# Four neighbouring rows per partition in a two-layer graph kernel on one core

**Profile.** One profiled execution on the slowest core, in us unless ns is written; L12 is line 12 of the kernel. 1 busy time (PEld: TensorE's weight loads), 2 busy tenths in 40 slices (PEclk: granted clock), 3 DMA queues, 4 the chain that ended last, 5 costly groups with the idle time before them and its releaser, 6 DMA issues.

```text
span 1950.2 us, 15165 instructions
## 1 busy us (share of the span) xinstructions
PE 1810.7 (93%) x4959; PEld 903.7 (46%) x4959; DVE 1692.3 (87%) x1903; ACT 1670.0 (86%) x1379; POOL 76.5 (4%) x126
## 2 busy tenths in 40 slices
PE   6877779798999898999999999999999999999995
PEld 3423324343444343444444444444444566666663
DVE  6998999999998999998989998999994687877787
ACT  8999999999999999999999999999992465555554
POOL 0000000000000000000000000000000000000001
PEclk9999989899999999999999999999999999999997
DMA  8555556676767666666666575666757999999993
GB/s 348 194 181 192 195 208 234 222 272 238 295 252 270 218 261 237 232 255 256 243 236 251 209 260 205 240 248 222 260 220 260 332 365 365 359 384 371 372 347 115
DMA packets 76063, 508.32 MB, mean 261 GB/s; under 512 B 9312, under 2 KB 10208, under 8 KB 18016
## 3 DMA queue, kind: packets, MB, share of 16 engines
q1 hardware_dynamic: 66240, 475.49, 65.4%
q0 software_dynamic: 9760, 31.99, 4.7%
HBM read 491.45 MB, written 15.99 MB: 260 GB/s over the span
## 4 chain that ended last, share of the span: by engine, by line
PE 43%; ACT 31%; DVE 13%; issue 12%; DMA 0%; SPq 0%; ACTq 0%; DVEq 0%; POOL 0%
PE acc L899 16%; ACT wt L418 10%; ACT wt L430 10%; ACT wt L424 8%; PE acc L993 7%; PE acc L928 7%; PE acc L940 3%; DVE wt L610 3%; PE acc L983 3%; DVE pair_lo L791 3%; PE acc L985 3%; PE acc L984 3%; DVE wt L604 2%; ACT pair_hi L494 1%; DMA pair<-in_adj 0%
## 5 line engine op out<-in xcount | busy, mean ns | idle before, releaser
L899 PE MATMUL acc<-wt,msg 128*128 128x512 f32 x2048 | 943.9, 609 | 97.3 <-DVE wt L610 97.3
L604 DVE SCALAR_TENSOR_TENSOR wt<-pair,wt 128x2048 f32<-128x2048 f32 x256 | 586.1, 2289 | 106.3 <-ACT wt L424 103.8
L899 PEld LDWEIGHTS acc<-wt,msg 128*128 128x128 f32 x2048 | 390.8, 195 | 602.4 <-issue 478.9
L610 DVE SCALAR_TENSOR_TENSOR wt<-pair,wt 128x2048 f32<-128x2048 f32 x256 | 584.7, 2284 | 0.0
L418 ACT ACTIVATE wt<-pair 128x2048 f32<-128x2048 f32 x256 | 485.3, 1896 | 9.3 <-PE acc L899 8.2
L424 ACT ACTIVATE wt<-wt 128x2048 f32<-128x2048 f32 x256 | 488.2, 1907 | 5.3
L430 ACT ACTIVATE wt<-wt 128x2048 f32<-128x2048 f32 x256 | 485.0, 1895 | 0.0
L791 DVE TENSOR_TENSOR pair_lo<-pair,pair_hi 128x1024 fp32r<-128x1024 f32 x174 | 210.1, 1219 | 76.7 <-ACT pair_hi L494 75.5
L928 PE MATMUL acc<-pair,tan 128*128 128x512 f32 x504 | 226.6, 592 | 0.0
L993 PE MATMUL acc<-pair,tan 128*128 128x512 f32 x440 | 196.2, 592 | 0.0
L494 ACT ACTIVATE pair_hi<-pair 128x1024 fp32r<-128x1024 f32 x174 | 174.8, 1048 | 16.3 <-PE acc L985 13.7
(11 more groups left out here) (156 smaller groups left out, 740.0 us busy)
## 6 DMA issues: line engine op xcount, KB each, us to landing
pair<-in_adj SPq DMA_DIRECT2D x398, 1024.0 KB, 5.6
other<-in_adj SPq DMA_DIRECT2D x51, 1024.0 KB, 6.9
early_sums<-part POOLq DMA_DIRECT2D x29, 256.0 KB, 5.5
part<-early_sums POOLq DMA_DIRECT2D x29, 256.0 KB, 6.7
x_in<-in_x_cols POOLq DMA_DIRECT2D x16, 256.0 KB, 5.8
tan<-in_x_cols SPq DMA_DIRECT2D x4, 1024.0 KB, 13.4
x_rows<-row POOLq DMA_DIRECT2D x16, 256.0 KB, 3.3
x_in<-x_rows POOLq DMA_DIRECT2D x16, 256.0 KB, 6.3
```

The lines of the kernel that those rows point to most:

```text
L604: v.scalar_tensor_tensor(buf, pair[b % NA][:, :, :], 0.5, buf, ALU.subtract, ALU.mult).then_inc(z_ready, 1)
L610: v.scalar_tensor_tensor(buf, pair[b % NA][:, :, :], 1.0, buf, ALU.is_lt, ALU.mult).then_inc(w_ready, 1)
L899: last = mm(acc0[odd][:, :], msg[:, b, t, :], wt[b % NX][:, t, :], start=(b == 0 and t == 0), stop=(b == NB - 1 and t == T - 1))
```

**Timings so far.**

- median of the timed runs: 1951.65 us
- the profiled execution's span: 1950.2 us
- TensorE busy: 1810.7 us, 93%
- VectorE, ScalarE busy: 87%, 86%
- GpSimd busy: 76.5 us, 4%
- TensorE busy in 1560 to 1900 us: 336.7 of 340 us
- granted clock of TensorE in 1560 to 1900 us: 1.00
- DMA share in 100 to 1500 us: 0.64
- DMA share in 1560 to 1900 us: 0.97
- moved over the span: 508.32 MB, 260 GB/s

**Reference program.**

```python
# layer 0
msg = x @ W + B
sens = exp(-(1 / adj - 1) ** 2 / 0.5)
x1 = layernorm(x + where(adj < 1, sens, 0) @ msg)
# layer 1: hyperbolic linear map, then the same matrix again
tan = logmap0(proj(mobius_add(proj(mobius_matvec(w1, x1)), proj(expmap0(b1)))))
y = proj(expmap0(relu(logmap0(proj(expmap0(adj @ tan))))))
out = layernorm(x1 + y)
```

**Change tried.** A row block's tile [128, 4, 128] held rows p, 128 + p, 256 + p and 384 + p in partition p. It now holds rows 4p to 4p + 3, so the four rows of 512 B that a partition stores or loads are neighbours in DRAM. The columns of `x` and both the rows and columns inside each block of `adj` are reordered to match before the launch; shapes of all arrays and tiles stay.

```diff
-    x1_blocks = x1_dram.rearrange("(n t p) f -> n p t f", t=T, p=P)
-    out_blocks = out.rearrange("(n t p) f -> n p t f", t=T, p=P)
+    x1_blocks = x1_dram.rearrange("(n p t) f -> n p t f", t=T, p=P)
+    out_blocks = out.rearrange("(n p t) f -> n p t f", t=T, p=P)
...
-        "x_cols": x.T,
+        "x_cols": x.reshape(NB, P, T, P).transpose(3, 0, 2, 1).reshape(P, N),
...
-        "adj": adj.reshape(NB, BLK, NB, T, P).transpose(0, 2, 4, 3, 1),
+        "adj": adj.reshape(NB, P, T, NB, P, T).transpose(0, 3, 4, 5, 2, 1).reshape(NB, NB, P, T, BLK),
```

**Effect.** The kernel after took 1956.29 us (median of 14 runs, 1951.26 to 1957.37) against 1952.33 us for the kernel before on the same chip (14 runs, 1946.66 to 1954.22).

A forecast was written before the change was run, and what follows sets the result against it. The prediction took TensorE to pace the late stage. Savings of 0.2 to 3 us from 1951.65 us, likely below 1, led to a forecast of 1950.5 us, between 1944 and 1956 us.

The forecast's parts named there:

- The forecast that the stage would not care: Last quarter: TensorE, not the 97% busy DMA, paces it; shorter row transfers save at most 2.8 us even if DMA-bound.
- the excess: Last quarter: software queue's 27.5 us against 24.7 us at the hardware queue's rate, 2.8 us in 340 us.
- The gain at the end: Last output store: issue falls from 756 to 549 ns, 0.2 us, and perhaps as much again in its landing.
- The step that failed: Kernel's end: only the last output's issue lies on the path, saving 0.2 us and perhaps as much in its landing.
- The rival that was priced: Late rows: row bursts delay adjacency loads, 0.7 us in each of 16, some 11 us, 1962 us; slower by over 0.5%: 0.04.

**Why the prediction was wrong in direction, and where it was right.**

**The main cause of the outcome.** The kernel became 3.7 us slower (ratio 1.0019 [1.0011, 1.0027]) because the DRAIN with which GpSimd ends the program grew from 0.96 to 4.39 us, by 3.43 us. It stands behind the last store's landing and all engines wait for it; the profiled spans differ by the same 3.43 us. With the last store issued by SyncE in place of GpSimd, the same layout took 1950.9 us, 2 us under the kernel before, though the DRAIN was still 4.31 us long: it then ran beside the last row block's small steps.

**Why the DRAIN grew.** Over twelve kernels its length was 65 ns and 81.6 ns for each of a number of GpSimd's last transfers: 11 of 122 before, 53 after. With sixteen transfers more in the new layout it was 69 and 5.70 us, with one transfer fewer 52 and 4.31 us. The traces suggest what sets the number: GpSimd works off its earlier transfers in pauses ahead of some issues, and the DRAIN does what is left. The pauses are there: in the kernel before by 1.7 us beyond the usual 0.28 us ahead of the 74th, and by 0.15, 0.2 and 0.97 us ahead of the 113th, 115th and 116th; in the kernel after only once, by 1.3 us ahead of the 114th. Take a "run" as a contiguous stretch in DRAM, and count for each transfer its runs and 16 more. In all twelve kernels the first pause comes where this count would pass one limit, somewhere between 16,272 and 16,416 (16,384 lies there). Wherever a kernel has this one pause alone, 69 transfers are worked off by the end of it, and the DRAIN has the rest: 122 - 69 = 53. The kernel before has so many runs (34,048 against 15,616) that it reaches the limit again at the 113th issue; by the 116th it has worked off 111, and 11 are left.

On this reading the new layout moved part of a bookkeeping that had run beside other work to the very end. It would also explain why changing only the scratch rows (21,760 runs) or only the output (27,904) cost the whole 3.43 us each: either leaves a single pause. Breaking the scratch rows up into 256 B runs (44,288 in all) brought the pauses back late in the kernel, the DRAIN to 1.21 us and the time to 1953.5 us, ratio to before 1.0002 [0.9993, 1.0011], with the outputs still in 2 KB runs. That the DRAIN follows the runs is shown by these kernels; the limit is a fit made afterwards, and that the pauses are a clearing of GpSimd's list of transfers is argued, not shown. Why the first pause leaves just 69 done, whether ahead of the 74th, the 98th or the 114th issue, stays open.

**The forecast that the stage would not care: right.** The prediction said that TensorE, not the DMA, paces the late stage, so shorter row transfers buy nothing there. After the change TensorE's longest sum of waits in 1560 to 1900 us was 2.9 us in the same place, and the software queue's share of the DMA was 8.1% as before. Two slips in the working change nothing. The 24.7 us that it worked out for the software queue at the other queue's rate are 24.6, so the excess is 2.9 us and not 2.8. And in the wider window that it read, 1520 to 1945 us, 2.9 us isn't TensorE's longest wait: there is one of 3.8 us, once, also for VectorE. With the DRAIN hidden in both layouts they took 1950.9 and 1951.6 us, intervals overlapping.

**The gain at the end: right in size, and given back at once.** The prediction gave 0.2 us for the last issue and about as much for its landing. From the last issue's start to the end of the wait for it the time fell from 2.73 to 2.30 us, 0.43 us. It is real, and eight times smaller than what follows it.

**The step that failed.** "On the path to the end lies one issue, the last output's": the sum had 0.2 us less for that issue, as much again for its landing, and ended there; what follows the landing was put at nothing, and it grew by 3.43 us. The trace of before had a gap there that could be read: last issue at 1946.11 us, 2.7 us to its landing, span's end at 1950.2 us, so 1.4 us were filled by something the sum didn't name. The trace's records name it: 0.96 us of DRAIN, and the rest branches and semaphores. Naming it would have widened the range upward; it would not have given the 4.39 us, since no row of before shows that length. The time that was forecast, 1950.5 us within 1944 to 1956 us, was missed by 0.3 us at the upper end, and the time went up where a small gain was summed. The 0.3 us say little, since the kernel before itself came out 0.7 us higher in 14 executions than in the three that the forecast started from; the wrong sign is the failure. That the time would stay within 0.5% held (0.19%), in part by luck: the term that the sum lacked is small beside 1950 us.

**The rival that was priced did not come.** It had longer bursts of row traffic delay the adjacency loads, 11 us in all. No wait for such a load is in the late stage after the change, and the median landing of these loads there went from 7.3 to 6.9 us.

**What to carry to other kernels.**

The sum of a change near the end must run to the end of the span, not to the last landing: subtract the last issue's start and its landing from the span, and ask what fills the rest. Where GpSimd issues many transfers, its closing DRAIN can cost several microseconds, and by a number of transfers that a mere change of layout shifts; let a hardware queue issue the last transfer, so that GpSimd is done earlier and the DRAIN runs beside other work. Look also for GpSimd's pauses ahead of its issues: by the reading above, work that was done there, beside other engines, can land at the end when the transfers become simpler. Making off-path transfers more regular bought nothing here, and even the 2 us gained came from the issuer, not from the layout.

**What the runs showed of the hardware that was not expected.**

- GpSimd's DRAIN at the end of the program took 0.72 to 5.70 us, 65 ns and a whole number of steps of 81.6 ns. It begins only when the wait for all of GpSimd's stores is over, so it isn't a wait for data under way, and it took 4.31 us as well where the last store was SyncE's and DRAIN began 7.7 us ahead of that store's issue.
- Two halves of a change each lengthened the DRAIN by the full 3.43 us, and by 3.43 us together. GpSimd's first pause ahead of an issue came, in all twelve kernels, where the stretches of DRAM that its transfers covered, with 16 more for each transfer, would pass one limit between 16,272 and 16,416: a count over the whole kernel, which no view of a single stage shows.
- A packet of 4 KB of the last store took 215 ns on average with 512 B rows and 169 ns with 2 KB runs, 64 packets in both cases. The Trainium skill's page "DMA: Bandwidth & Descriptors", section "SWDGE vs HWDGE vs iDMA", says that a packet holds preferably at most 4096 B; the trace agrees, with 64 packets of 4096 B for 256 KB in either layout. So the number of packets in the profile doesn't tell how long the runs are; their time does.
- The same last store issued by SyncE took 0.35 us to issue where GpSimd took 0.54 us, in the new layout.
